# Local-attention masks written by ScalarE instead of TensorE, blank pieces on another queue, and an earlier transpose in a fused attention and expert kernel

## What was changed

The mask of a head's scores was put into the bank by a matmul of the identity with `mask_k`; now ScalarE copies `mask_k` into the bank at the end of the slot two heads earlier, and TensorE's scores add to it (for the first two heads of all, the matmul stays). The zeros of `expert_in` are written in 20 pieces instead of 10, issued from ScalarE's queue instead of SyncE's. The transposes of x (T0, T1) move from slot 0 to slots 15 and 16 of the step before; the projections Q0 and K0 move from slot 2 to slots 0 and 1, OT0 and OT1 from slot 1 to slot 2, LOC from slot 14 to slot 15. The counters of the ring are built from one list of all jobs.

```diff
--- before.py
+++ after.py
@@ -43,9 +43,9 @@
 
 
 SLOT_JOBS = {
-    0: ["A.T0", "A.T1"],
-    1: ["D.OT0", "D.OT1"],
-    2: ["A.Q0", "A.K0"],
+    0: ["P.T0", "P.T1", "A.Q0"],
+    1: ["A.K0"],
+    2: ["D.OT0", "D.OT1"],
     3: ["A.Q1", "A.K1"],
     4: ["D.WO0", "D.WO1"],
     5: ["A.GQ", "A.V0"],
@@ -57,9 +57,9 @@
     11: ["C.R3", "D.H1"],
     12: ["C.PR0", "D.LG"],
     13: ["C.PR1"],
-    14: ["D.LOC", "L.LT2", "C.PR2", "C.PR3"],
-    15: ["C.RP"],
-    16: ["C.RO0", "C.RO1", "L.LT3"],
+    14: ["L.LT2", "C.PR2", "C.PR3"],
+    15: ["D.LOC", "C.RP", "N.T0"],
+    16: ["N.T1", "C.RO0", "C.RO1", "L.LT3"],
 }
 
 
@@ -75,20 +75,24 @@
 GATES = 8
 NORM2 = 7
 NORM1 = 5
-ALL_JOBS = [j for s in range(17) for j in SLOT_JOBS[s]]
-PRO = [j for j in ALL_JOBS if j[0] == "A"]
-FIRST = [j for j in ALL_JOBS if j[0] != "D"]
-LAST = [j for j in ALL_JOBS if j[0] != "A"]
-EPI = [j for j in ALL_JOBS if j[0] == "D"]
-ORDER = {"pro": PRO, "first": FIRST, "mid": ALL_JOBS, "last": LAST, "epi": EPI}
-BEFORE = {"pro": [], "first": PRO, "mid": ALL_JOBS, "last": ALL_JOBS, "epi": LAST}
-START = {"pro": 0, "first": len(PRO), "mid": len(PRO) + len(FIRST)}
-START["last"] = START["mid"] + (B - 2) * len(ALL_JOBS)
-START["epi"] = START["last"] + len(LAST)
+STEPS = [("pro", -1), ("first", 0)] + [("mid", i) for i in range(1, B - 1)] + [("last", B - 1), ("epi", B)]
+BEHIND = {"P": 1, "N": 2, "A": 1, "C": 0, "L": 0, "D": -1}
 
 
 def batch_of(name, step):
-    return {"A": step + 1, "C": step, "L": step, "D": step - 1}[name[0]]
+    return step + BEHIND[name[0]]
+
+
+def runs_in(kind, step, name):
+    if name[0] == "P":
+        return kind == "pro"
+    if name[0] in "CL" and kind in ("pro", "epi"):
+        return False
+    return (1 if name[0] == "N" else 0) <= batch_of(name, step) < B
+
+
+JOBS = [(i, name) for k, i in STEPS for slot in range(17) for name in SLOT_JOBS[slot] if runs_in(k, i, name)]
+JOB_AT = {job: n for n, job in enumerate(JOBS)}
 
 
 class Job:
@@ -97,18 +101,12 @@
 
     def __init__(self, kind, step, name):
         self.kind = kind
-        at = ORDER[kind].index(name)
-        turns = (step - 1) if kind == "mid" else 0
-        self.bank = (START[kind] + at) % SB
-        self.done = START[kind] + at + 1 + len(ALL_JOBS) * turns
+        at = JOB_AT[(step, name)]
+        self.bank, self.done = at % SB, at + 1
+        self.before = None
         if at >= SB:
-            prev = ORDER[kind][at - SB]
-            self.before = (prev, batch_of(prev, step))
-        elif BEFORE[kind]:
-            prev = BEFORE[kind][at - SB]
-            self.before = (prev, batch_of(prev, step - 1))
-        else:
-            self.before = None
+            i, prev = JOBS[at - SB]
+            self.before = (prev, batch_of(prev, i))
 
 
 class Signal:
@@ -177,14 +175,16 @@
             ZC = 206
             zero = sb("zero", [P, ZC])
             slots_zeroed = sem("slots_zeroed")
-            N_ZERO, ZERO_ROWS = 10, SLOTS // P // 10
-
-            def zero_slots(sp, parts):
+            N_ZERO, ZERO_ROWS = 20, SLOTS // P // 20
+
+            ZERO_AT = (5, 6, 7, 9, 10, 11, 12, 13)
+
+            def zero_slots(eng, parts):
 
                 for i in parts:
                     block = xs_d[i * ZERO_ROWS * P:(i + 1) * ZERO_ROWS * P, :].rearrange("(p r) d -> p (r d)", p=P)
                     n = ZERO_ROWS * ROW // ZC
-                    sp.dma_start(block.rearrange("p (n c) -> p n c", n=n),
+                    eng.dma_start(block.rearrange("p (n c) -> p n c", n=n),
                                  zero[:, :].unsqueeze(1).to_broadcast([P, n, ZC])).then_inc(slots_zeroed, 16)
 
             wq_h, wq_l = sb("wq_h", [P, KD, D], F32R), sb("wq_l", [P, KD, D], F32R)
@@ -330,6 +330,7 @@
             gate_ready = sig("gate_ready", 1)
             s1_full, s1_free = sig("s1_full", 18), sig("s1_free", 18)
             mxp_ready = sig("max_parts_ready", 2)
+            s2_masked = sig("s2_masked", H)
             s2_full, exp_ready, pv_done = sig("s2_full", H), sig("exp_ready", H), sig("pv_done", 4)
             pv_out = sig("pv_out", 4)
             lt_done = sig("local_done", 4)
@@ -372,7 +373,7 @@
             read_by = {"A.GQ": (gq_ready, 1), "A.GK": (gk_ready, 1), "A.GV": (gk_ready, 2), "C.RP": (remt_ready, 1),
                        "D.LG": (lg_ready, 1), "D.LOC": (loc_ready, 1)}
             for i in range(2):
-                read_by.update({f"A.T{i}": (hT_ready, i + 1), f"A.Q{i}": (rest_ready, 2 * i + 1), f"A.K{i}": (rest_ready, 2 * i + 2),
+                read_by.update({f"P.T{i}": (hT_ready, i + 1), f"N.T{i}": (hT_ready, i + 1), f"A.Q{i}": (rest_ready, 2 * i + 1), f"A.K{i}": (rest_ready, 2 * i + 2),
                                 f"C.RO{i}": (rm_ready, i + 1), f"D.OT{i}": (ot_ready, i + 1), f"D.WO{i}": (ao_ready, i + 1),
                                 f"D.H{i}": (h2t_ready, i + 1)})
             for i in range(4):
@@ -399,10 +400,10 @@
                         if self.head is not None:
                             self.head(kind, s, c, slot)
                         for name in SLOT_JOBS[slot]:
-                            if name not in ORDER[kind]:
+                            if (s, name) not in JOB_AT:
                                 continue
                             stage, what = name.split(".")
-                            b, p = batch_of(name, s), c if stage in "CL" else 1 - c
+                            b, p = batch_of(name, s), c if stage in "CLN" else 1 - c
                             fn = self.jobs.get(what.rstrip("0123456789"))
                             if fn is not None:
                                 fn(Job(kind, s, name), b, p, int(what[-1]) if what[-1].isdigit() else 0)
@@ -642,10 +643,11 @@
                             if is0(b):
                                 pe.wait_ge(ones_set, 16 * 4)
                             pe.wait_ge(max_in.sem, max_in.at(b, 3 * half + 3))
-                        if not (is0(b) and h < 2):
-                            pe.wait_ge(exp_ready.sem, exp_ready.at(b, h - 1))
                         r = S2[h % 2]
-                        mm(r[:, :], ident_b[:, :], mask_k[:, :, :], start=True, stop=False, skip_group_check=True)
+                        if is0(b) and h < 2:
+                            mm(r[:, :], ident_b[:, :], mask_k[:, :, :], start=True, stop=False, skip_group_check=True)
+                        else:
+                            pe.wait_ge(s2_masked.sem, s2_masked.at(b, h - 1))
                         for w in range(NB):
                             last = mm(r[:, w * W:(w + 1) * W], k_st[p][:, h * S + w * W:h * S + w * W + 2 * W],
                                       q_st[p][:, h, w * W:(w + 1) * W], start=False, stop=(w == NB - 1), skip_group_check=True)
@@ -788,6 +790,14 @@
                         act.wait_ge(lg_ready.sem, lg_ready.at(b, 1))
                         nc.scalar.activation(lge[:, :, :], lg[:, :, :], ACT.Exp).then_inc(lge_ready.sem, 1)
 
+                    def set_mask(h):
+                        nc.scalar.activation(S2[h % 2][:, :], mask_k[:, :, :], ACT.Copy).then_inc(s2_masked.sem, 1)
+
+                    def tail(kind, s, c, slot):
+                        if kind in ("first", "mid", "last") and slot < (H if kind != "last" else H - 2):
+                            act.wait_ge(exp_ready.sem, exp_ready.at(s, slot + 1))
+                            set_mask(slot)
+
                     def head(kind, s, c, slot):
                         if kind == "first" and slot == 3:
                             act.wait_ge(sem("mod_transposed"), 1)
@@ -797,6 +807,12 @@
                             nc.scalar.activation(wv_h[:, :, :], wv_f, ACT.Copy).then_inc(weights_hi, 1)
                             act.wait_ge(wg_in, 16)
                             nc.scalar.activation(wg_h[:, :, :], wg_f, ACT.Copy).then_inc(weights_hi, 1)
+                        if kind == "pro" and slot == 8:
+                            act.wait_ge(sem("zero_set"), 1)
+                            zero_slots(nc.scalar, range(4))
+                        if kind == "first" or is1(s):
+                            if slot in ZERO_AT:
+                                zero_slots(nc.scalar, [4 + 8 * s + ZERO_AT.index(slot)])
                         if kind == "pro" and slot == 4:
                             act.wait_ge(shapes, N_SHAPES)
                             nc.scalar.activation(mask_q[:, :, :], bc(see_q.unsqueeze(1), [P, NT, SEEN]), ACT.Copy).then_inc(masks_spread, 1)
@@ -827,7 +843,7 @@
 
                     prelude()
                     steps(Run(act, {"T": job_T, "Q": job_Q, "K": job_K, "GQ": job_GQ, "V": job_V, "PR": job_PR,
-                                    "RP": job_RP, "OT": job_OT, "H": job_H, "LG": job_LG}, head))
+                                    "RP": job_RP, "OT": job_OT, "H": job_H, "LG": job_LG}, head, tail))
 
 
                 @block.vector
@@ -1362,12 +1378,6 @@
                                 if kind == "first":
```

(6 more changed lines are left out.)

## The computation

```python
h = layernorm(x) * (1 + ca) + sa                      # x [8, 512, 256]
Q, K, V = h @ wq, h @ wk, h @ wv                      # 16 heads of 16
# local window: blocks of 64 queries see 128 keys
mask = (j > i) & (j <= i + 64) & (block > 0 or j >= 64)
sc = where(mask, einsum(Qb, Kw) / 4, -inf)
local = softmax(sc) @ Vw
...
x = x + ga * ((sigmoid(Q.gl) * local + sigmoid(Q.gr) * remote) @ w_out)
h = layernorm(x) * (1 + cb) + sb
# experts: first 320 tokens of each expert, in order of arrival
dispatch = einsum('tec,td->ecd', sec_mask, tokens)
ans = combine(relu(dispatch @ w1) @ w2) * prob
return x + gb * ans
```

## Baseline

| what | value |
|---|---|
| median time of 3 runs | 791.26 us (786.43 to 791.28) |
| profiled execution: its time, its span | 788.35 us, 786.6 us |
| TensorE busy in the span | 682.2 us, 87% |
| VectorE, ScalarE, GpSimd busy | 537.6, 352.5, 347.0 us |
| first and last exponential of a head start at | 56.4 and 478.3 us |
| exponential of a head (128x512), ScalarE | x128, mean 596 ns |
| mask matmul of a head (128x512), TensorE | x128, record of 389 ns in the median |
| one wait of TensorE's first mask matmul of a step for the maxima's DMA | 6.2 us |
| GpSimd's one wait for the blank pieces | 9.1 us |

### One profiled run, no edit

One profiled execution on the slowest core, in us unless ns is written; L12 is line 12 of the kernel. 1 busy time (PEld: TensorE's weight loads), 2 busy tenths in 40 slices (PEclk: granted clock), 3 DMA queues, 4 the chain that ended last, 5 costly groups with the idle time before them and its releaser, 6 DMA issues. The chain is left out here.

```text
span 786.6 us, 22685 instructions
## 1 busy us (share of the span) xinstructions
PE 682.2 (87%) x9069; PEld 580.2 (74%) x9069; DVE 537.6 (68%) x1475; ACT 352.5 (45%) x738; POOL 347.0 (44%) x354
## 2 busy tenths in 40 slices
PE   4697949989989899899899887349999999999995
PEld 3575737757768667677677565239999999999994
DVE  6847837867977868778768664546757775777562
ACT  3313515435544444444455343046546654665451
POOL 3202103424334445435333353114766676667656
PEclk9958979999999999999999999659999999999998
DMA  7563793875434335346144243375777576667411
GB/s 220 156 153 98 202 184 109 219 171 172 135 130 113 105 131 157 101 131 173 62 126 134 104 137 117 120 228 163 232 206 230 190 235 203 222 196 229 140 47 48
DMA packets 98890, 122.57 MB, mean 156 GB/s; under 512 B 8813, under 2 KB 87752, under 8 KB 98802
## 3 DMA queue, kind: packets, MB, share of 16 engines
q1 hardware_dynamic: 92146, 103.42, 46.6%
q0 software_dynamic: 6656, 17.89, 6.2%
HBM read 64.31 MB, written 28.45 MB: 118 GB/s over the span
## 5 line engine op out<-in xcount | busy, mean ns | idle before, releaser
L815 ACT ACTIVATE p_t<-bank 128x512 f32<-128x512 f32 x128 | 76.1, 596 | 147.8 <-PE bank L650 147.8
L1622 DVE SCALAR_TENSOR_TENSOR h_l<-bank,h_h 128x320 fp32r<-128x320 f32 x128 | 62.3, 487 | 73.2 <-ACT h_h L1583 68.8
L1207 POOL TENSOR_TENSOR parts<-rest,parts 128x512 bf16<-128x512 f32 x32 | 37.2, 1163 | 121.8 <-DVE parts L877 121.8
L1019 DVE TENSOR_REDUCE nmx<-bank 128x4 f32<-128x384 f32 x128 | 67.1, 549 | 22.9 <-PE bank L618 22.5
L1506 PE MATMUL bank<-h_h,w_h 128*128 128x320 f32 x256 | 80.5, 314 | 1.9 <-DVE h_l L1622 0.7
L1506 PE MATMUL bank<-xt_h,w_h 128*128 128x320 f32 x256 | 80.0, 312 | 1.4 <-DVE xt_l L1617 1.4
L1506 PE MATMUL bank<-xt_h,w_l 128*128 128x320 f32 x256 | 79.7, 311 | 0.0
L1506 PE MATMUL bank<-xt_l,w_h 128*128 128x320 f32 x256 | 79.7, 311 | 0.0
L1506 PE MATMUL bank<-h_l,w_h 128*128 128x320 f32 x256 | 79.1, 309 | 0.0
L1506 PE MATMUL bank<-h_h,w_l 128*128 128x320 f32 x256 | 79.1, 309 | 0.0
L1583 ACT ACTIVATE h_h<-bank 128x320 fp32r<-128x320 f32 x128 | 56.0, 437 | 31.0 <-PE bank L1506 31.0
(11 more groups left out here) (239 smaller groups left out, 1899.1 us busy)
## 6 DMA issues: line engine op xcount, KB each, us to landing
q_stack_or_weights<-in_L_ffn_w SPq DMA_DIRECT2D x32, 1024.0 KB, 7.1
q_stack_or_weights<-parts SPq DMA_DIRECT2D x96, 128.0 KB
k_stack<-parts SPq DMA_DIRECT2D x96, 128.0 KB, 2.4
expert_in<-zero SPq DMA_DIRECT2D x10, 1030.0 KB, 12.0
residual<-expert_in SPq DMA_DIRECT2D x16, 259.0 KB
xin<-in_L_attn_x SPq DMA_DIRECT2D x8, 512.0 KB, 3.8
rows<-in_L_attn_x SPq DMA_DIRECT2D x8, 512.0 KB, 3.6
out_rows<-rows SPq DMA_DIRECT2D x8, 512.0 KB, 3.8
```

Of the source, the lines that this page charges most:

```text
L815: nc.scalar.activation(p_t[slot % NPT][:, :], S2[slot % 2][:, :], ACT.Exp).then_inc(exp_ready.sem, 1)
L1019: v.tensor_reduce(nmx[:, :, h], S1[n % 2][:, 0:NT * SEEN].rearrange("p (t j) -> p t j", t=NT), AX_X, ALU.max, negate=True).then_inc(s1_fre ...
L1207: g.tensor_tensor(parts[m][:, 2, :], rest[m % 2][:, :], parts[m][:, 1, :], ALU.subtract).then_inc(p3_ready.sem, 1)
L1622: v.scalar_tensor_tensor(h_l[:, m, :], UP[m % NU][:, 0:CAP], 0.0, h_h[:, m, :].bitcast(F32), ALU.max, ALU.subtract).then_inc(h_split.sem, 1)
```

## On the chip

New time over old: 0.9928, so faster.

The changed kernel takes 785.6 us (median of 20 runs, 778.27 to 792.25) against 791.07 us, a ratio of 0.9928 with a 95% interval of 0.9907 to 0.9948: 0.7% faster, 5.5 us, where 23 us were forecast. The profiled execution is the fastest of the 20 (778.27 us, span 776.6 us), so its span shows 10 us less than before, and its steps may be a little shorter than in most runs.

A forecast was written before the change was run, and what follows sets the result against it. The prediction took TensorE to bound the kernel where the change acts. Its terms summed as 791 - 22 - 1 = 768 us, with a range of 756 to 785 us.

The forecast's parts named there:

- TensorE bounds the steps, and a mask's room is 0.23 us, 29 us in all: In the steps TensorE is the bound; 126 mask matmuls leave it, each slot 0.23 us, 29 us off the end.
- 75% of it stays, 22 us: In the steps, shorter heads bring VectorE nearer the bound and turn part into waits; 75% of 29 us kept, 22 us.
- The copies find room on ScalarE, and few are waited for: ScalarE takes 126 mask copies of 596 ns, 9.5 us a step, to about 35 of 50 us; few waited for.
- Blank pieces, set to 0: In the early steps, halved and spread pieces disturb stack loads less, but their issue holds ScalarE; counted as 0 us.
- The fear that their issue holds ScalarE: Inside the steps, 10 of 16 issues at 4.4 us stall TensorE: 44 us, kernel 806 us; slower, chance 0.07.
- The new order is worth 0 to 3 us: At the start of a step, earlier transposes and projections loosen the work, worth 0 to 3 us.

## Looking back

### Why the prediction was wrong

**The main cause.** The change frees 3.6 us a step on TensorE and its new order of the jobs takes most or all of it away again. With K0's projection in slot 1, VectorE does K0's rest ahead of the parts of the row maxima, and the first operation of these parts takes 0.77 us there instead of 0.18. TensorE then stands 2.1 us in slot 3 of each of the six steps between the first and the last, and in four of the six its granted clock falls from 1.00 to between 0.51 and 0.61 for the next 3.5 us, which makes the step 1.5 us longer. Two runs show that it is this order. With the masks put back on TensorE and all else as changed, the kernel took 785.58 us, just what it takes with them on ScalarE (785.6). With VectorE's two pieces of work exchanged and all else as changed, it took 771.05 us, 12 to 15 us less; the fourth to sixth of the eight steps fell from 52.6 or 54.1 us to 51.2, the wait from 2.1 to 0.3 us, and the clock in these steps stayed at 1.00. So wait and fall together cost 1.4 or 2.9 us of a step. What is not shown: the exchange was not run with the masks on TensorE, where the wait is 1.7 us, so how much of the 12 to 15 us belongs to the masks and how much to the order alone stays open, and so does the share of the slow operation, which the exchange takes away too.

A second cost, which the exchange does not touch, lies outside the middle steps: in the profiled execution the first exponential comes 7.2 us later and the last step takes 5.2 us more. Against both stand the new blank pieces, worth 11.9 us alone, while the new order alone made the kernel 2.2 us slower. Order and masks without the new pieces were not run.

**TensorE bounds the steps, and a mask's room is 0.23 us, 29 us in all.** Right as room, wrong as a bound: what TensorE is spared does not simply come off the end, as the next step shows. The Trainium skill, "TensorE: Matmul & The Clock Gate", in "Wait — 56ns, not 53.3ns?", has 215.7 ns from start to start for 512 columns at the full clock and 426.7 ns at the lower; the traces agree at the lower with 0.43 us and show a little more, 0.23 us, at the full one.

**75% of it stays, 22 us.** This step failed. With only the masks moved, in the old order, the kernel gained 8.5 us: 1.8 us in a middle step, since TensorE's waits for VectorE and GpSimd rose from 3.7 to 5.2 us. Its first three steps gained nothing (174.1 us against 173.3); TensorE still waited 7.2 us for the DMA of the maxima there, and GpSimd's wait for the old blank pieces grew from 9.1 to 12.2 us. In the new order the move gained 0. The share was a guess from VectorE's mean (41.65 of 53 us busy). It should have been read from the waits, one by one, with the time by which each result is ready ahead of TensorE. The kernel with VectorE's work exchanged keeps 2.8 of the 3.6 us in a middle step and ends near the forecast, but that does not bear the forecast out: it has the new blank pieces, by themselves worth 11.9 us, which the forecast had at 0.

**The copies find room on ScalarE, and few are waited for.** Right. With the mask left out altogether the kernel that does the parts first took 769.26 us against 771.05, its steps no shorter.

**Blank pieces, set to 0.** This term was mis-sized: halved, spread and issued by ScalarE, they alone took 11.9 us off. Which of the three did it was not tried. The 6.2 us wait for the maxima's DMA and GpSimd's 9.1 us were in the page and could have been counted. The fear that their issue holds ScalarE did not come true: it took 547 ns in the median and 1750 at most, where SyncE's pieces, twice as large, took 968 and 4411.

**The new order is worth 0 to 3 us.** The sign was wrong. Alone it cost 2.2 us, on top of the new pieces 6.3 us. It delays the first exponential, alone from 56.4 to 63.8 us: TensorE now stands 6.17 us for the normed x of the second batch before it may start the first batch's scores, where before it stood 5.4 us for the maxima. The step behind gives most of this back. It lengthens the last step, alone by 6.5 us and in the changed kernel by 5.2. There TensorE waits 2.9 us for GpSimd's half of `o`, with no projections to fill the time, and its clock in that step is 0.81 where it was 1.00. Whether GpSimd is late because the scatter of tokens now stands one slot later was not tried.

**In sum**, as ratios to the kernel before: the new blank pieces alone 0.9849, the new order added 0.9929, the masks on ScalarE added 0.9928.

### What to carry to other kernels

Work taken off the busiest engine is worth nothing until the results that it then waits for are ready earlier too: list its waits in one step, and for each result how long ahead of its use it is done, before trusting a share of busy time. When jobs are moved between slots, look at the order that this gives on every engine; here two pieces of VectorE's work in the wrong order cost 1.6%, 12 to 15 us. And time the parts of a change alone: the least noticed part was the best one, and the three together were slower than it.

### What the runs showed of the hardware

- Behind a stand of 2.1 us between busy stretches TensorE's clock fell (2.4 to 1.2 GHz, matmuls 0.43 us apart instead of 0.23) in four of six equal steps, which made the stretch from head 3 to head 4 take 7.2 us instead of 5.7. In the two kernels of this order with the masks on TensorE the stand at this place is 1.7 us, and the clock did not fall behind it in any of the six steps. That is no border: with VectorE's work exchanged it fell once behind a stand of 1.1 us, to 0.64 in the mean of the 3 us around its end. The Trainium skill, "TensorE: Matmul & The Clock Gate", in "What's actually happening", puts it so that the default state is throttled and activity releases it; the trace fits this, with 0.51 to 0.61 granted behind the wait.
- A cast of 128x32 on VectorE took 0.77 us instead of the usual 0.18 when it started at 278.25 us inside a GpSimd operation on tensors (277.82 to 278.97 us). The same pair stands in all six steps of kind mid, and each time the cast ends about 0.05 us behind GpSimd's operation. With VectorE's work exchanged none of the 16 casts of that line took over 0.24 us. Whether GpSimd held it was not tried.
- A copy of 128x512 bf16 from SBUF into PSUM costs ScalarE 601 ns, as much as an exponential of 128x512 f32 from PSUM (598).
